# Macaron block on one core: reordered start, a packed shared tile and statistics two chunks ahead

## The edit

1. Loads: the rows of chunk 0 are issued first, then a smaller constant block (the six 128-column mask halves are loaded apart, later). Semaphores are parted, so that the first statistics wait for the rows and the small block alone, and gate and up weights don't share one with the down weights.
2. The low parts of weight groups 0 and 1 are made by VectorE and not by GpSimd; group 2 stays on GpSimd.
3. In chunk 0, gate and up products 0 to 2 are issued ahead of the transposes of the routing weights, and products 0 to 5 ahead of the first down product; then the down products catch up to two behind.
4. The input statistics of chunk 1 stand ahead of the routing, those of chunk 2 at the end of chunk 0, those of chunks 3 to 7 in chunks 1 to 5. Each of the latter brings a Sqrt on ScalarE and a reciprocal with one Newton step on VectorE.
5. The last tile packs the shared gate columns and the shared up columns in one 128-column weight tile: three products in place of six, in all 16 chunk passes. Silu and the two multiplications of this tile work on 64 partitions.
6. The loops over chunks on TensorE, ScalarE and VectorE are written out (`Fori` becomes a Python loop).

```diff
-            sp.dma_start(small[:, :], small_in).then_inc(s["consts_loaded"], 16)
             load_x(sp, 0)
+            sp.dma_start(small[:, :], small_in[:, 0:SMALL]).then_inc(s["small_loaded"], 16)
...
             load_group(sp, 0)
             load_x(sp, 1)
+            sp.dma_start(half_f32, small_in[:, SMALL:]).then_inc(s["half_loaded"], 16)
             load_group(sp, 1)
+            load_down(sp, 0)
+            load_down(sp, 1)
...
-                mm3(pe, psU[j % 3], [w[:, c] for w in wu], xp, True, True) \
-                    .then_inc(s["gate_up_ps"], 1)
+                if j < HT - 1:
+                    m = mm3(pe, psU[j % 3], [w[:, c] for w in wu], xp, True, True)
+                m.then_inc(s["gate_up_ps"], 1)
...
+            def setup_downs(j):
+                return max(0, min(2 * j - 9, j - 2))
...
+                    if setup and j == XT + 1:
+                        prep_cwT(0, psY)
-                    if j == XT and not last:
+                    if j == XT + setup and not last:
...
-                    if j >= LAG:
+                    if setup:
+                        for d in range(setup_downs(j - 1), setup_downs(j)):
+                            down(g, d, first)
+                    elif j >= LAG:
                         down(g, j - LAG, first)
...
-                    prep_cwT(g0)
                 ffn_chunk(g0, True, False, setup=g0 == 0)
-                with pe.Fori(g0 + 1, g0 + NC - 1) as g:
+                for g in range(g0 + 1, g0 + NC - 1):
                     ffn_chunk(g, False, False)
...
+                    if 0 < g < NC - 2 and j == 8:        # ScalarE
+                        row_std(g + 2)
...
             row_std(0)
+            split_hi(0)
             prep_copy(0)
+            row_std(1)
             prep_sigmoid(0, True)
-            split_hi(0)
             split_hi(1)
-            prep_cwT(0)
-            row_std(1)
...
+            def split_lo(k, w):                          # VectorE
+                c = split_columns(k, w)
+                dst = (wg, wu)[w]
+                dve.wait_ge(wsplit_hi[k], w + 1)
+                tt(dst[1][:, c], stage[:, k % 2, w, 0:c.stop - c.start], f32(dst[0][:, c]), ALU.subtract) \
+                    .then_inc(wsplit[k], 1)
...
-                    if first and g0 == 0 and j in FIRST_STATS:
-                        c = FIRST_STATS[j]
-                        dve.wait_ge(x_loads[c], 16)
-                        chunk_stats(c, c)
+                    if g < NC - 2 and j == at_input_stats:
+                        dve.wait_ge(x_loads[g + 2], 16)
+                        rows_stats(g + 2)
+                    if g < NC - 2 and j == at_input_stats + 1:
+                        rows_mean(g + 2, input_stats(g + 2))
+                    if 0 < g < NC - 2 and j == 18:
+                        finish_std(g + 2)
...
+                    if setup and j == 2:
+                        split_lo(1, 0)
+                        split_lo(1, 1)
+                        dve.wait_ge(s["half_loaded"], 16)
+                        nc.vector.tensor_copy(half[:, :], half_f32).then_inc(s["half_ready"], 1)
+                        dve.wait_ge(s["half_ready"], 1)
+                    for k in range(setup_scaled(j - 1), setup_scaled(j)) if setup else (j,):
+                        scale(g, k, first)
...
-            dve.wait_ge(s["consts_loaded"], 48)
+            dve.wait_ge(s["small_loaded"], 16)
             dve.wait_ge(x_loads[0], 16)
             chunk_stats(0, 0)
             finish_std(0)
             normalise(0, "xn_ready")
-            nc.vector.tensor_copy(half[:, :], small[:, P:7 * P])
+            dve.wait_ge(x_loads[1], 16)
+            chunk_stats(1, 1)
+            split_lo(0, 0)
             xT_low(0)
+            split_lo(0, 1)
             for k in ROUTING:
                 ROUTING[k](0)
-            dve.wait_ge(x_loads[1], 16)
-            chunk_stats(1, 1)
             finish_std(1)
...
-            for w in range(2):                           # GpSimd
-                split_lo(0, w)
-            for w in range(2):
-                split_lo(1, w)
             for w in range(2):
                 split_lo(2, w)
```

More of the change, by code:

```diff
@@ L52 @@
 NPT = len(PT_GROUPS)
-SMALL = 7 * P + E + TB * G * G
+SMALL = P + E + TB * G * G
 W_GROUPS = 3
@@ L65, in constants @@
     tie = np.broadcast_to((np.arange(G)[None, :] < np.arange(G)[:, None]), (P, TB, G, G))
-    small = np.concatenate([ident, *halves, iota, tie.reshape(P, -1)], 1)
+    small = np.concatenate([ident, iota, tie.reshape(P, -1), *halves], 1)
     return small.astype(np.float32)
@@ L91, in build @@
         ident = small[:, 0:P]
-        iota = small[:, 7 * P:7 * P + E]
-        tie = small[:, 7 * P + E:].rearrange("p (t a b) -> p t a b", t=TB, a=G)
+        iota = small[:, P:P + E]
+        tie = small[:, P + E:].rearrange("p (t a b) -> p t a b", t=TB, a=G)
         half = sb("half", [P, 6 * P], BF16)
@@ L97, in build @@
         wg = [sb(f"wg_{n}", [P, HC], F32R) for n in ("hi", "lo")]
-        wu = [sb(f"wu_{n}", [P, HC], F32R) for n in ("hi", "lo")]
+        wu = [sb(f"wu_{n}", [P, HC - P], F32R) for n in ("hi", "lo")]
         wd = sb("wd", [P, HC])
@@ L113, in build @@
         spread = work[:, 10 * CH:].rearrange("p (k c) -> p k c", k=NSPREAD)
+        half_f32 = work[:, 5 * CH:5 * CH + 6 * P]
         prob = work[:, 0:4 * PW].rearrange("p (r i c) -> p r i c", r=2, i=2)
@@ L169, in build @@
         psT, psA, psO = pairs[2], bank[6], bank[7]
-        names = """consts_loaded attn_w_loaded
+        names = """small_loaded gate_loaded half_loaded half_ready attn_w_loaded
             stat_dve stat_act stat_rows stat_bn rsqrt
@@ L183, in build @@
         w_loads = [sem(f"s_w_load{k}") for k in range(W_GROUPS)]
+        wd_loads = [sem(f"s_wd_load{k}") for k in range(W_GROUPS)]
         spread_loads = [sem(f"s_spread{k}") for k in range(NSPREAD)]
@@ L228, in build, with split_columns @@
         ROUTE = 37
+        def split_columns(k, w):
+            return slice(k * GT * P, min((k + 1) * GT, HT - w) * P)
         def pair(b, p):
@@ L263, in transposed, with input_stats, middle_stats @@
             return dst[:, :, h, :], src
-        STD = [(0, 1, 1), (1, 2, 2), (2, NC, NC), (0, NC - 1, 2 * NC - 1), (NC - 1, NC, 2 * NC),
-               (2, NC, 3 * NC)]
+        def input_stats(c):
+            return c if c < 4 else 2 * c - 3
+        def middle_stats(c):
+            return min(2 * c + 4, c + NC)
+        STD = [(c, c + 1, input_stats(c) + 1) for c in range(NC)]
+        STD += [(0, NC - 1, middle_stats(NC - 2) + 1), (NC - 1, NC, 2 * NC), (2, NC, 3 * NC)]
+        STD_MIDDLE, STD_MIDDLE_LAST, STD_FFN = NC, NC + 1, NC + 2
         XT, LOGITS, YT, CWT = 2, 5, 8, 18
-        SPLIT_LAST = 1, 2
+        SPLIT_LAST = 4, 5
         AW_SLOT = 11
@@ L276, in load_group, with load_down @@
             def load_group(sp, k):
+                for w, src in enumerate((wg_in, wu_in)):
+                    c = split_columns(k, w)
+                    sp.dma_start(stage[:, k % 2, w, 0:c.stop - c.start], src[:, c]).then_inc(w_loads[k], 16)
+            def load_down(sp, k):
                 cols = slice(k * GT * P, (k + 1) * GT * P)
-                for w, src in enumerate((wg_in, wu_in)):
-                    sp.dma_start(stage[:, k % 2, w, :], src[:, cols]).then_inc(w_loads[k], 16)
-                sp.dma_start(wd[:, cols], wd_in[:, cols]).then_inc(w_loads[k], 16)
+                sp.dma_start(wd[:, cols], wd_in[:, cols]).then_inc(wd_loads[k], 16)
             def load_x(sp, c):
@@ L285, in load_x @@
                     .then_inc(x_loads[c], 16)
-            sp.dma_start(small[:, :], small_in).then_inc(s["consts_loaded"], 16)
             load_x(sp, 0)
-            sp.dma_start(gate_w[:, :], gate_in).then_inc(s["consts_loaded"], 16)
-            sp.dma_start(bias[:, :], bias_in.partition_broadcast(P)).then_inc(s["consts_loaded"], 16)
+            sp.dma_start(small[:, :], small_in[:, 0:SMALL]).then_inc(s["small_loaded"], 16)
+            sp.dma_start(gate_w[:, :], gate_in).then_inc(s["gate_loaded"], 16)
+            sp.dma_start(bias[:, :], bias_in.partition_broadcast(P)).then_inc(s["gate_loaded"], 16)
             load_group(sp, 0)
             load_x(sp, 1)
+            sp.dma_start(half_f32, small_in[:, SMALL:]).then_inc(s["half_loaded"], 16)
             load_group(sp, 1)
+            load_down(sp, 0)
+            load_down(sp, 1)
             for c in range(2, NC):
@@ L299, in _ @@
                 load_group(sp, k)
+                load_down(sp, k)
             def spread_weights(g, first, store=None, after_attention=False):
@@ L361, in logits @@
                 pe.wait_ge(s["xT_hi"], g + 1)
+                if isinstance(g, int) and g == 0:
+                    pe.wait_ge(s["gate_loaded"], 32)
                 for t in range(TB):
@@ L380, in gate_up @@
                 xp = [of_chunk(t, g) for t in xT_parts]
-                mm3(pe, psG[j % 3], [w[:, c] for w in wg], xp, True, True)
```

(127 more changed lines are left out.)

1 line of the change is left out of this document (removed).

## The computation

```python
x = x + 0.5 * ffn(layernorm(x))                 # macaron: FFN, attention, FFN; x is 8 x 512 x 128
x = x + attn(layernorm(x))                      # attn(h) = h + softmax(causal(q k^T / 8)) v Wo, 16 heads of 64
x = x + 0.5 * ffn(layernorm(x))
# ffn, per token
logits = h @ gate_weight.T                      # 32 experts, 4 groups: best 2 groups, then the top 6 experts
eo     = (silu(h @ w_gate[e]) * (h @ w_up[e])) @ w_down[e]      # width 64 each
routed = sum_e cw[e] * eo                       # cw: top-6 sigmoid scores, normed, times 0.2
shared = (silu(h @ sg) * (h @ su)) @ sd         # width 64
anchor = anchor expert of the first choice, 16 of width 32
out    = routed + shared + 0.1 * anchor
```

## The kernel as it stood

| | before |
|---|---|
| median time (lowest to highest of 3) | 1490.11 us (1487.82 to 1490.38) |
| the profiled execution: its own time, its span | 1488.8 us, 1487.0 us |
| TensorE matmul busy | 1436.2 us, 97% |
| VectorE busy | 1082.8 us, 73% |
| ScalarE busy | 806.6 us, 54% |
| GpSimd busy | 294.5 us, 20% |

### One profiled run, no edit

The page is one execution under the profiler, slowest core; times in us unless marked ns, Lnnn a source line. Parts: engine busy times, 40 slices in busy tenths (PEclk is TensorE's granted clock), DMA queues, the critical chain, the costliest instruction groups (busy, mean ns, idle before and its releaser), DMA issues.

```text
span 1487.0 us, 28766 instructions
## 1 busy us (share of the span) xinstructions
PE 1436.2 (97%) x9664; PEld 959.0 (64%) x9664; DVE 1082.8 (73%) x2421; ACT 806.6 (54%) x1907; POOL 294.5 (20%) x589
## 2 busy tenths in 40 slices
PE   2999999999988999999999999999899999999998
PEld 1666666666655666666666666666566666666665
DVE  6977877787676666676767677767767877687775
ACT  2443334333356777777777777787644334433422
POOL 2100000000013444434443444344400000000000
PEclk9999999999999999999999999999999999999999
DMA  5343333333310000000000000000033333333332
GB/s 185 128 166 110 104 116 102 111 101 112 114 44 1 2 2 2 2 2 1 2 2 2 2 2 2 1 2 2 2 108 103 117 119 113 104 116 119 111 113 85
DMA packets 58854, 97.80 MB, mean 66 GB/s; under 512 B 6144, under 2 KB 15360, under 8 KB 58752
## 3 DMA queue, kind: packets, MB, share of 16 engines
q1 hardware_dynamic: 58752, 96.44, 20.4%
HBM read 92.75 MB, written 3.67 MB: 65 GB/s over the span
## 4 chain that ended last, share of the span: by engine, by line
PE 90%; DVE 5%; ACT 3%; issue 1%; DMA 1%; POOL 0%; SPq 0%; POOLq 0%; ACTq 0%; DVEq 0%
PE banks L391 19%; PE banks L197 14%; PE banks L199 13%; PE banks L198 13%; PE banks L519 9%; PE banks L484 9%; PE banks L505 5%; PE banks L532 3%; PE banks L494 2%; PE banks L353 2%; ACT work L803 1%; PE banks L363 1%; DVE work L1156 1%; DVE work L1124 1%; DVE q_lo L1201 1%
## 5 line engine op out<-in xcount | busy, mean ns | idle before, releaser
L748 ACT ACTIVATE work<-banks 128x512 f32<-128x512 f32 x336 | 200.6, 598 | 459.1 <-PE banks L199 439.4
L391 PE MATMUL banks<-work,wd 128*128 128x512 f32 x672 | 343.0, 593 | 0.3 <-DVE work L1156 0.3
L1124 DVE TENSOR_TENSOR work<-banks,work 128x512 f32<-128x512 f32 x336 | 231.9, 690 | 150.9 <-ACT work L748 146.0
L803 ACT ACTIVATE work<-banks,nmax 128x512 f32<-128x512 f32 (+3 forms) x512 | 264.0, 527 | 39.0 <-DVE nmax L1212 39.0
L1358 POOL TENSOR_SCALAR work<-work,rrec 128x512 f32<-128x512 f32 (+3 forms) x512 | 262.9, 536 | 0.0
L197 PE MATMUL banks<-xT_hi,wg_hi 128*128 (+1 forms) x336 | 248.3, 739 | 0.1
L1156 DVE TENSOR_TENSOR work<-work 128x512 f32<-128x512 f32 x320 | 226.0, 706 | 15.1 <-DVE work L1124 9.5
L1212 DVE TENSOR_REDUCE nmax<-banks 128x2 f32<-128x1024 f32 (+3 forms) x256 | 198.9, 819 | 10.8 <-PE banks L494 6.6
L1227 DVE COPY stage<-banks 128x1024 f32<-128x1024 f32 (+1 forms) x128 | 122.1, 954 | 59.0 <-PE banks L505 58.9
L391 PEld LDWEIGHTS banks<-work,wd 128*128 128x128 f32 x672 | 126.1, 189 | 34.1 <-DVE work L1156 2.7
L198 PE MATMUL banks<-xT_lo,wg_hi 128*128 (+1 forms) x336 | 133.0, 396 | 0.0
(11 more groups left out here) (130 smaller groups left out, 2186.3 us busy)
## 6 DMA issues: line engine op xcount, KB each, us to landing
work<-cw_rows SPq DMA_DIRECT2D x320, 256.0 KB, 3.1
x<-in_x SPq DMA_DIRECT2D x8, 256.0 KB, 6.7
out_rows<-x SPq DMA_DIRECT2D x8, 256.0 KB, 2.2
cw_rows<-cwT SPq DMA_DIRECT2D x16, 96.0 KB, 1.9
stage<-in_w_gate SPq DMA_DIRECT2D x3, 448.0 KB, 5.5
stage<-in_w_up SPq DMA_DIRECT2D x3, 448.0 KB, 6.1
wd<-in_w_down SPq DMA_DIRECT2D x3, 448.0 KB, 6.8
stage<-in_wq SPq DMA_DIRECT2D x1, 512.0 KB, 4.0
```

Of the source, the lines that this page charges most:

```text
L391: pe.matmul(psY, wd[:, j * P:(j + 1) * P], z[part_slot(j)], start=j == 0, stop=j == HT - 1, skip_group_check=True).then_inc(s["down_ps"], 1)
L748: nc.scalar.activation(silu[j % 2], psG[j % 3], ACT.Silu) \
L803: m = nc.scalar.activation(prob[:, p % 2, i, o:o + w], ps[:, i, so:so + w], ACT.Exp, bias=nmax[:, p % 2, i, qb:qb + 1], accum_out=rsum[:, ...
L1124: tt(gated[j % 3], psU[j % 3], silu[j % 2], ALU.mult) \
```

## Expected

TensorE was taken to bound the steady FFN, a chain through VectorE the start. 10.5 us from the packed tile outside chunk 0 and 14 us in the start, 24.5 us off 1490.11 us, gave 1466 us, range 1459 to 1474.

## On the chip

Run time went down by 1.6%.

The changed kernel takes 1466.04 us (median of 4, 1463.99 to 1466.96) against 1488.96 us for the kernel before, measured beside it (1487.54 to 1490.38). The ratio is 0.9843, 95% interval 0.983 to 0.9856: 23 us less. The forecast was 1466 us, worked out from a kernel before of 1490.11 us.

The account below looks back on a forecast made before the run.

Parts of the forecast that it names:

- the sum: Whole kernel: 14 us gained in the start and 10.5 us by the packed tile outside chunk 0, 24.5 us together.
- TensorE is the limit in the steady FFN: Steady FFN: TensorE busy 50.00 of 50 us, VectorE 38.95; three products of 0.24 us less per pass, 11 us in all.
- Writing out the loops gives nothing: Loops over chunks: written out, they gain nothing where TensorE has no gap.
- Rows and small constants loaded first give 2 us: Start: first statistics waited for the bias, landed at 7.07 us; rows and small constants first give 2 us.
- GpSimd's low parts hold up four operations of the routing by about 7 us: Routing of chunk 0: four VectorE operations beside GpSimd's weight low parts lose about 7 us, regained when VectorE makes them.
- First scaled tile near 30 us: Chunk 0: the first scaled tile comes near 30 us in place of 39.21 us.
- By then six gate and up products are done and not three: Chunk 0, TensorE: when the first scaled tile comes, six gate and up products are done, not three.
- Chunk 0 is through at 70 us, against 84 us before: End of chunk 0: 68 us, or 70 us with some VectorE stalls, against 84 us before; start gain 14 us.
- the 30 us from which the sum counts: Chunk 0: from the first scaled tile near 30 us, TensorE has about 38 us of work, so through at 68 us.
- the 2 us allowed for stalls: Chunk 0: some stalls from VectorE move its end from 68 to 70 us.
- The slower case: Five chunks: table swaps and new statistics stall TensorE over 5 us in each, 1493 us; not expected, slower given 0.02.

## Review

### Why the prediction was right

The kernel went from 1488.96 to 1466.04 us; forecast were 1466 us in 1459 to 1474. **The main cause is the start: chunk 0 of the first FFN ends 13.6 us sooner, at 77.6 in place of 91.3 us. VectorE's routing of chunk 0 is no longer held up by GpSimd (7.5 us) and begins 1.9 us sooner, TensorE works ahead meanwhile, and VectorE has room for TensorE's pace because five statistics left chunk 0. The other 10 us are three matmuls less in each of the other 15 FFN passes.** "Scaled tile" below is a tile multiplied by the token's expert weight, which its down product needs.

That the measured median is the forecast to 0.04 us is luck: the sum was 24.5 us off 1490.11 us, and measured were 22.9 us off 1488.96 us (23.6 us between the two traces). Point by point:

- *TensorE is the limit in the steady FFN, so the packed shared tile gives 0.7 us in each of 16 passes, 11 us.* Right. With the packing alone undone the kernel took 1477.06 us, 11.0 us more. By stretches it gave 5.0 us in chunks 1 to 7 of the second FFN and 4.3 us in those of the first, where 0.6 us went into a new wait at their end.
- *Writing out the loops gives nothing.* Not tried by itself, but the changed kernel with the packing undone took 343.06 us for chunks 1 to 7 of the first FFN and the kernel before 343.07 us, so loops, moved statistics and added Sqrts together cost and give nothing there.
- *Rows and small constants loaded first give 2 us.* Right in size: the routing began 1.9 us sooner than before; with the old order of loads the first statistics moved by 2.7 us, the routing by 1.7 us and the end of chunk 0 by 1.9 us. The total (1467.03 us) doesn't tell it apart.
- *GpSimd's low parts hold up four operations of the routing by about 7 us.* Right: the routing went from 16.6 to 9.1 us, 7.5 us less. The Trainium skill, page "SBUF — State Buffer", section "SBUF: two separate sides", says that VectorE and GpSimd share a pair of SBUF ports under an exclusive lock, held for a whole instruction, which a VectorE operation with two SBUF inputs needs beside a GpSimd operation that reads SBUF; the trace agrees, with small operations of 0.17 to 0.19 us stretched to 2.0 us, one for each GpSimd operation of 2.07 us. With these low parts alone put back on GpSimd the end of chunk 0 moved by 4.1 us and not 7.5, as two of the four GpSimd operations then run ahead of the routing: two of its operations took 2 us and not four.
- *First scaled tile near 30 us.* It came at 29.79 us.
- *By then six gate and up products are done and not three.* This step was off by one: five were done at 30.5 us, and the first down product began at 33.2 us. The ten matmuls that start from 25.7 to 29.4 us came 0.41 us apart on average and not 0.235, which is 1.6 us more, and the sixth product stood behind the next chunk's logits (0.9 us), for which TensorE waited 0.5 us, as ScalarE had first to do a weight copy of 0.94 us.
- *Chunk 0 is through at 70 us, against 84 us before.* Right (66.1 us for the transposes of the routing weights in place of 78.8, and two more tiles), with two errors inside that cancel, which is luck: the down products began 3.2 us after the 30 us from which the sum counts, 0.9 us of it logits that the sum had among its small products, so 2.3 us were lost; and the 2 us allowed for stalls were hardly used, as TensorE waited only 0.2 us for scaled tiles.
- *A term that the sum didn't name: VectorE's load in chunk 0.* Five of the six chunk statistics left it. Put back alone, they cost 7.4 us at the end of chunk 0 and 6.7 us in all (1472.69 us), TensorE being busy for 14.75 of 19 us from 31 us on in place of 18.74. In the kernel before the same statistics held TensorE up little (busy for 49.4 of 50 us from 40 to 90 us), so taking them out is a condition of the gain more than a gain of its own. The forecast took TensorE's pace after the first scaled tile for given; it holds only with these statistics gone.
- *The slower case, 5 us of stalls in each chunk with new statistics and swaps of ScalarE's tables:* nothing of it. With them removed from chunks 1 to 5, chunks 1 to 7 took 338.80 us in place of 338.79.

The parts of the start don't add up one by one. Undone alone, the order of TensorE cost 10.8 us, the statistics 7.4, the low parts 4.1 and the loads 1.9 us, together 24 us, where the start as a whole won 13.6. The clearest case: with TensorE in its old order, low parts on VectorE gave an end of chunk 0 at 88.4 us and on GpSimd one at 87.7 us. Taking the contention away was then worth nothing, since VectorE's 2 us of low parts and a cast stood between the third product and the first scaled tile. It paid 4.1 us only with the first products ahead of the routing's end, when VectorE did this work while the routing weights were stored and broadcast. How the 10.8 us part between the three products ahead of the transposes of the routing weights and the longer lead over the first down product (six products and not four) wasn't tried.

### What to carry to other kernels

Look for small VectorE operations whose duration in one stretch is that of a GpSimd operation beside them; that stretch is worth more than the busy times say. Freeing one engine in a start-up chain pays only if the limiting engine has work to put there and the freed engine's own added work lands in a wait: judge such parts together, as undoing them one by one gave 24 us for a gain of 13.6. And once the limiting engine is busy throughout, only its removed work counts (0.6 to 0.7 us a pass here, for 0.7 us of matmuls), and side work on the others is free until it fills their slack, as the statistics did when they were put back into chunk 0.

### What the hardware showed beside

- Not only operations with two SBUF inputs are held up by GpSimd. The cast of 768 float32 columns to bfloat16, with one SBUF input, took 0.55 us alone and 2.43 us beside a GpSimd operation of 2.33 us (with TensorE's old order alone put back). In the changed kernel a multiplication that reads PSUM and SBUF kept its 0.69 us at 33.01 us, inside a GpSimd operation that ran from 32.39 to 34.67 us. The Trainium skill, page "SBUF — State Buffer", section "Who interferes with whom", says that casts can enter a mode that takes the shared ports, and that at most one SBUF input outside such modes doesn't contend; both agree with these numbers.
- TensorE lost its pace between 25.7 and 29.4 us, after a stretch from 20.9 to 25.1 us with only four transposes in it: most matmuls came 0.43 us apart, granted clock 0.72 from 25 to 31 us, so the 1.2 GHz level in part of it. The kernel before had such a spacing too, from 34.2 to 36.3 us, behind a wait of 17.0 us, where the profile's granted clock reads 1.00. Why the two disagree there stays open; look at the distance of matmul starts and not at the clock column alone.
- The attention, which the change doesn't touch, took between 704.8 and 708.2 us with the first chunk after it in the traces of the eight kernels. Ends of the whole kernel are therefore coarse by 2 us or so, and marks inside it, such as the end of chunk 0, tell parts of 2 to 4 us.
